# Two-layer attention and expert kernel: the expert stage as one block, its loop reordered, results scattered to the output

### What is the reference?

```python
x = x + _L0_xattn_ref(_layernorm(x), ...)      # stage 1
x = x + _L0_ffn_ref(_layernorm(x), ...)        # stage 2
x = x + _L1_xattn_ref(_layernorm(x), ...)      # stage 3
x = x + _L1_ffn_ref(_layernorm(x), ...)        # stage 4, which the change is about

def _L1_ffn_ref(hidden_states, router_w, gate_w, up_w, down_w, shared_gate_w, shared_up_w, shared_down_w):
    SEQ, BS, D, F, E = (128, 2, 256, 256, 8)
    x = hidden_states.reshape(-1, D)
    logits = x @ router_w
    expert_idx = jnp.argmax(logits, axis=-1)
    score = jax.nn.sigmoid(jnp.max(logits, axis=-1))
    xs = x * score[:, None]
    out = jnp.zeros_like(x)
    for e in range(E):
        m = (expert_idx == e)[:, None]
        xe = jnp.where(m, xs, 0.0)
        h = jax.nn.silu(xe @ gate_w[e]) * (xe @ up_w[e])
        out = out + jnp.where(m, h @ down_w[e], 0.0)
    shared = jax.nn.silu(x @ shared_gate_w) * (x @ shared_up_w) @ shared_down_w
    return (out + shared).reshape(...)
```

### What does the change do?

The expert stage becomes one block. The list is cleared in small pieces during stage 3, and its rows are one element longer: the last holds the token's number. The logits are computed with the tokens stationary, so they need no transposing back, and the transposes of tokens use twice as many PSUM banks. ScalarE scales the tokens, with a bias. `x_sb` with the shared expert's result is stored to a DRAM tensor `base`; in the loop GpSimd gathers for each tile the rows of `base` that belong to it, VectorE adds them to the `down` result, and GpSimd scatters the sum to the output. The second list, the 32 gathers after the loop and the adds after them are gone. TensorE's order in the loop is now gate and up (j+1), down (j-1), rows (j+3), hidden (j). The loops of this stage are nearly all unrolled in the program.

```diff
@@ stage 3: SyncE @@
+            for n in range(NE - T + 2):
+                clear_rows(sp, n)
             if T > 2:
                 with sp.Fori(1, T // 2) as u:
-                    load_context(sp, 2 * u, 0)
-                    load_context(sp, 2 * u + 1, 1)
+                    for i in range(2):
+                        load_context(sp, 2 * u + i, i)
+                        clear_rows(sp, NE - T + 2 * u + i)
@@ stage 4: TensorE before the shared expert @@
-            pe.wait_ge(s["c_in"], 16 * 4)
             def logits(g):
+                if g == 0:
+                    have(pe, s["router_in"], 16)
                 have(pe, s["xT_used"], KD * (g + 1))
-                have(pe, s["l_used"], g)
-                for k in range(KD):
-                    mm = pe.matmul(b_l[0:E1, :], router[:, k, :], xT[:, k, bass.ds(GTOK * g, GTOK)], ...)
-                mm.then_inc(s["lT_done"], 1)
-            def transpose_logits(g):
-                ...
+                for t in range(GT * g, GT * (g + 1)):
+                    for k in range(KD):
+                        mm = pe.matmul(logit[:, t, :], xT[:, k, t * P:(t + 1) * P], router[:, k, :], ...)
+                mm.then_inc(s["l_done"], 1)
@@ scaling: VectorE before, ScalarE after @@
-                            dve.tensor_scalar(routed[:, t, :], x_sb[:, t, :], mv[:, t, 0:1], score[:, bass.ds(t, 1)], ALU.subtract, ALU.mult).then_inc(s["scored"], 1)
+            def scale_tokens(begin, end):
+                for t in range(begin, end):
+                    if t % GT == 0 and t >= SENT:
+                        q = t // GT
+                        act.wait_ge(gone[q % QUADS], 16 * GT * (q // QUADS))
+                    act.activation(sent[:, t % SENT, 0:D], x_sb[:, t, :], ACT.Identity, bias=shift[:, t:t + 1], scale=score[:, t:t + 1]).then_inc(s["scored"], 1)
@@ SyncE @@
-            for g in range(G):
-                sp.wait_ge(s["res_done"], GT * (g + 1))
-                sp.dma_start(out_view[:, g * GT:(g + 1) * GT, :], x_sb[:, g * GT:(g + 1) * GT, :]).then_inc(s["out_done"], 16)
+            for g in range(G):
+                sp.wait_ge(s["res_done"], 2 * (g + 1))
+                sp.dma_start(base_view[:, g * GT:(g + 1) * GT, :], x_sb[:, g * GT:(g + 1) * GT, :]).then_inc(s["base_out"], 16)
+            all_sent(sp)
+            for j in range(FIRST_LOADS, NE):
+                load_rows(sp, j)
@@ TensorE's loop @@
-                if real(j - 1):
-                    down(j - 1, 1 - slot, experts % E1)
-                if real(j + 1):
-                    gate_up(j + 1, 1 - slot, experts // E1)
-                if real(j):
-                    transpose_hidden(j)
-                if real(j + 2):
-                    transpose_rows(j + 2, slot)
+                if real(j + 1):
+                    gate_up_rows(j + 1, experts // E1)
+                if real(j - 1):
+                    down_rows(j - 1, experts % E1)
+                if real(j + 3):
+                    transpose_rows(j + 3)
+                if real(j):
+                    transpose_hidden(j)
@@ VectorE, in the loop @@
+                    have(dve, e["y_done"], j)
+                    have(dve, kept_in[i], 16 * ((j - 1) // KEPT + 1))
+                    have(dve, y_out[i], 16 * ((j - 1) // KEPT))
+                    dve.tensor_tensor(y[:, i, :], b_y[(j - 1) % 2][:, 0:D], kept[:, i, :], ALU.add).then_inc(e["y_used"], 1)
@@ GpSimd @@
+            all_sent(pool)
+            for j in range(FIRST_LOADS):
+                load_rows(pool, j)
+            pool.wait_ge(s["kept_set"], 1)
+            pool.wait_ge(s["base_out"], 16 * G)
+            def gather_kept(j):
+                loaded(pool, j)
+                have(pool, e["y_used"], j - KEPT + 1)
+                pool.indirect_dma_start(kept[:, j % KEPT, :], None, base, rows_of(j), bounds_check=last_row, oob_is_err=False).then_inc(kept_in[j % KEPT], 16)
+            def scatter_rows(j):
+                have(pool, e["y_used"], j + 1)
+                pool.indirect_dma_start(out_rows, rows_of(j), y[:, j % KEPT, :], None, bounds_check=last_row, oob_is_err=False).then_inc(y_out[j % KEPT], 16)
+            for j in range(-2, NE + 1):
+                if real(j + 2):
+                    gather_kept(j + 2)
+                if real(j - 1):
+                    scatter_rows(j - 1)
-                    pool.dma_start(rows_out[bass.ds((j - 1) * P, P), :], y[:, 1 - slot, :]).then_inc(y_out[1 - slot], 16)
-            for t in range(T):
-                pool.indirect_dma_start(routed[:, t, :], None, rows_out, ...).then_inc(y_in[t // GT], 16)
```

More of the change, by code:

```diff
@@ new lines, in experts1 @@
+        router = sb("d_router", [P, KD, E1])
+        s_raw = sb("d_s_raw", [P, KD + 1, 2 * F1])
+        s_w = [sb(f"d_s_w{i}", [P, KD + 1, 2 * F1], F32R) for i in range(2)]
+        s_gu = [w[:, 0:KD, :].rearrange("p k (n f) -> p k n f", n=2) for w in s_w]
+        s_dn = [w[:, KD, :].rearrange("p (k d) -> p k d", k=KF) for w in s_w]
+        before_me = sb("d_before", [P, P])
+        ones = sb("d_ones", [P, P])
+        rank8 = sb("d_rank8", [P, E1])
+        tile_no = sb("d_tile_no", [P, NE])
@@ new lines, in experts1 @@
+        lnv = sb("d_lnv", [P, T])
+        top = sb("d_top", [P, T])
+        score = sb("d_score", [P, T])
+        shift = sb("d_shift", [P, T])
+        first = sb("d_first", [P, T])
+        pick = sb("d_pick", [P, T, E1])
+        chosen = sb("d_chosen", [P, T, E1])
+        runs = [sb(f"d_run{i}", [P, T, E1]) for i in range(2)]
+        tiles = [sb(f"d_tiles{i}", [P, E1]) for i in range(3)]
+        start = sb("d_start", [P, E1])
+        past = sb("d_past", [P, NE, E1])
+        row = sb("d_row", [P, T])
@@ new lines, in experts1 @@
+        number = sb("d_number", [P, NE])
+        packed = sb("d_packed", [P, NE + 2])
+        sg = sb("d_sg", [P, 2, GTOK])
+        hid = sb("d_hid", [P, KF, GTOK])
+        xg = [sb(f"d_xg{i}", [P, KD, GTOK], F32R) for i in range(2)]
+        hg = [sb(f"d_hg{i}", [P, KF, GTOK], F32R) for i in range(2)]
+        rT = sb("d_rT", [P, 2, KD, P])
+        esg = sb("d_esg", [P, F1])
+        ehid = sb("d_ehid", [P, F1])
+        hT = sb("d_hT", [P, KF, P])
+        kept = sb("d_kept", [P, KEPT, D])
@@ new lines, in experts1 @@
+        s = {n: sem("d_" + n) for n in names}
+        gone = [sem(f"d_gone{i}") for i in range(QUADS)]
+        names = ("rT_done", "rT_used", "gu_done", "silu_done", "h_done", "hT_done", "hT_used", "y_done", "y_used")
+        e = {n: sem("de_" + n) for n in names}
+        r_in = [sem(f"de_r_in{i}") for i in range(ROWS)]
+        FIRST_LOADS = 3
+        first_in = [sem(f"de_first_in{i}") for i in range(FIRST_LOADS)]
+        kept_in = [sem(f"de_kept_in{i}") for i in range(KEPT)]
+        y_out = [sem(f"de_y_out{i}") for i in range(KEPT)]
@@ L1839, in experts1 @@
         block = stack.enter_context(nc.Block())
-        LOADS = [(NE + 1 - i) // 2 for i in range(2)]
         def real(j):
-            return not isinstance(j, int) or 0 <= j < NE
-        def steps(eng, body):
-            first, last = 4, (NE - 3) // 2 * 2
-            for j in range(-1, first):
-                body(j, j % 2)
-            with eng.Fori(first // 2, last // 2) as u:
-                body(2 * u, 0)
-                body(2 * u + 1, 1)
-            for j in range(last, NE + 1):
-                body(j, j % 2)
+            return 0 <= j < NE
@@ L1857, in _, with all_sent @@
+        def all_sent(eng):
+            for i in range(QUADS):
+                eng.wait_ge(gone[i], 16 * GT * ((G - 1 - i) // QUADS + 1))
         @block.sync
         def _(sp):
[L1859 to L1867 removed]
@@ new lines, in logits @@
+            def logits(g):
+                if g == 0:
+                    have(pe, s["router_in"], 16)
+                have(pe, s["xT_used"], KD * (g + 1))
+                for t in range(GT * g, GT * (g + 1)):
+                    for k in range(KD):
+                        mm = pe.matmul(logit[:, t, :], xT[:, k, t * P:(t + 1) * P], router[:, k, :], start=(k == 0), stop=(k == KD - 1))
+                mm.then_inc(s["l_done"], 1)
+            transpose_tokens(0)
+            for g in range(1, G):
+                transpose_tokens(g)
+                logits(g - 1)
@@ new lines, in _, with gate_up @@
+            logits(G - 1)
+            def gate_up(g):
+                have(pe, s["xg_split"], g + 1)
+                for f in range(KF):
+                    for which, bank, used, done in ((0, b_gate[f], "silu_done", "gate_done"), (1, b_up[f], "h_done", "up_done")):
+                        have(pe, s[used], KF * (g - 1) + f + 1)
+                        m = 0
+                        for k in range(KD):
+                            for a, b in SPLITS:
+                                mm = pe.matmul(bank[:, :], s_gu[a][:, k, which, f * P:(f + 1) * P], xg[b][:, k, :], start=(m == 0), stop=(m == 3 * KD - 1))
+                                m += 1
+                        mm.then_inc(s[done], 1)
@@ new lines, in down @@
```

(192 more changed lines are left out.)

477 lines of the change are left out of this document (102 added, 375 removed).

### What did one profiled run look like?

One profiled execution on the slowest core, in us unless ns is written; L12 is line 12 of the kernel. 1 busy time (PEld: TensorE's weight loads), 2 busy tenths in 40 slices (PEclk: granted clock), 3 DMA queues, 4 the chain that ended last, 5 costly groups with the idle time before them and its releaser, 6 DMA issues. The chain is left out here.

```text
span 1996.9 us, 49472 instructions
## 1 busy us (share of the span) xinstructions
PE 1730.3 (87%) x17248; PEld 1428.5 (72%) x17249; DVE 1347.3 (67%) x3073; ACT 1178.8 (59%) x2181; POOL 913.8 (46%) x870
## 2 busy tenths in 40 slices
PE   4788888878999995899999999999999996888880
PEld 3666666655888885788888888888888883674540
DVE  5999999956344445688787888778787873752222
ACT  3777777743232223688888888888888873322220
POOL 2677767723000001566666666666666650251116
PEclk8899999978999998899999999999999998999995
DMA  5000000013000002200000000000000003022215
GB/s 155 7 6 5 5 7 5 3 48 126 1 0 0 0 0 74 70 10 4 8 8 8 8 8 8 8 8 5 7 8 8 9 5 120 21 71 64 71 61 171
DMA packets 62571, 60.31 MB, mean 30 GB/s; under 512 B 11088, under 2 KB 58320, under 8 KB 61872
## 3 DMA queue, kind: packets, MB, share of 16 engines
q1 hardware_dynamic: 57568, 46.03, 7.5%
q0 software_dynamic: 4944, 13.51, 2.0%
HBM read 40.90 MB, written 18.61 MB: 30 GB/s over the span
## 5 line engine op out<-in xcount | busy, mean ns | idle before, releaser
L1417 POOL TENSOR_TENSOR c_qk_p<-c_qk,c_zero 128x512 f16<-128x512 f32 x128 | 133.1, 1040 | 269.9 <-PE c_b_t L1203 146.3
L1298 ACT COPY c_qkT<-c_b_t 128x1024 f16<-128x1024 f16 x256 | 255.6, 999 | 0.0
L1347 DVE TENSOR_REDUCE c_ssq<-c_sq 128x4 f32<-128x512 f32 x256 | 173.5, 684 | 86.0 <-ACT c_sq L1281 82.4
L1241 PEld LDWEIGHTS c_b_out<-c_wm,c_pc 128*128 128x128 f32 x1536 | 198.0, 188 | 19.5 <-DVE c_pc L1376 5.8
L1241 PE MATMUL c_b_out<-c_wm,c_pc 128*128 128x256 f32 x1536 | 203.7, 282 | 5.1 <-DVE c_pc L1376 3.3
L1190 PE MATMUL c_b_q<-c_wq,c_xT 128*128 128x512 f32 x768 | 202.3, 400 | 0.0
L1354 DVE SCALAR_TENSOR_TENSOR c_qk<-c_b_k,c_inv,c_gain 128x128 f32<-128x128 f32 x512 | 144.1, 344 | 83.1 <-ACT c_inv L1288 83.1
L1190 PEld LDWEIGHTS c_b_q<-c_wq,c_xT 128*128 128x128 f32 x768 | 147.3, 192 | 34.8
L1232 PE MATMUL c_b_pc<-c_probT,c_ctx_z 128*128 128x128 f32 x1024 | 147.7, 288 | 9.1 <-issue 5.1
L841 ACT ACTIVATE b_sg<-b_gate 128x512 f32<-128x512 f32 x64 | 38.3, 598 | 192.0 <-PE b_gate L779 191.8
L1419 POOL TENSOR_TENSOR c_qk_p<-c_qk,c_qk_p 128x512 f16<-128x512 f32 x128 | 151.1, 1181 | 0.0
(11 more groups left out here) (288 smaller groups left out, 4509.8 us busy)
## 6 DMA issues: line engine op xcount, KB each, us to landing
d_row_in<-expert_rows_in SPq DMA_DIRECT2D x39, 128.0 KB, 2.0
expert_rows_out<-d_y POOLq DMA_DIRECT2D x39, 128.0 KB, 2.0
x_sb<-in_x SPq DMA_DIRECT2D x4, 1024.0 KB, 8.8
c_ctx_z<-in_ctx SPq DMA_DIRECT2D x64, 64.0 KB, 2.3
out<-x_sb SPq DMA_DIRECT2D x8, 512.0 KB, 3.2
expert_rows_in<-d_zeros SPq DMA_DIRECT2D x1, 2560.0 KB, 17.1
expert_rows_in<-d_zeros SPq DMA_DIRECT2D x1, 2432.0 KB, 10.7
a_ctx<-in_ctx SPq DMA_DIRECT2D x32, 64.0 KB, 1.8
```

What stands on the lines that cost most here:

```text
L1241: mm = pe.matmul(b_out[:, 0:D], pc[a][:, h, :], wm[b][:, ch.c * CH + h, :], start=(ch.c == 0 and h == 0 and m == 0), stop=(ch.c == CHUNKS ...
L1298: act.copy(qkT[:, i, :, :, :].rearrange("p a h n -> p (a h n)"), b_t[i][:, :].bitcast(F16)).then_inc(s["t_used"], 1)
L1347: dve.tensor_reduce(ssq[:, i * CH:(i + 1) * CH], sq[:, i, :].rearrange("p (h d) -> p h d", d=HD1), AX.X, ALU.add).then_inc(s["ssq_done"], 1)
L1417: pool.tensor_tensor(high[:, 0], qk[:, 0, :], zero[:, :].broadcast_to([P, CH * HD1]), ALU.add).then_inc(s["q_high"], 1)
```

### What were the times without the change?

| what | value |
|---|---|
| median of three runs | 1999.38 us |
| span of the profiled execution | 1996.9 us |
| its own matmul, VectorE, ScalarE and GpSimd busy time | 1730.3, 1347.3, 1178.8, 913.8 us |
| matmuls of stage 3 end, first transposes of stage 4 begin | 1658.3, 1667.5 us |
| first matmul of the shared expert | 1707.4 us |
| first rows loaded, last `down` matmul of the loop done | 1793.7, 1943.4 us |
| VectorE busy from 1740 to 1750 us | 10.00 us |
| GpSimd busy from 1950 to 1990 us, matmuls in the same time | 29.83 us, none |

### What did the forecast say?

Only the last 340 us were to change, in four parts with different limits, TensorE setting the loop's pace. Savings of 48, 16, 10, 3, 5 and 3 us, less 1 us for stage 3, sum to 84 us: 1915 us, range 1900 to 1938.

### Did it help?

The edit saved 3.6% of the run time.

The changed kernel took 1928.38 us (median of four runs, 1925.38 to 1930.11) against 1999.95 us for the kernel before (median of four runs, the three given above and one more), a ratio of 0.9641 with a 95% interval of 0.9627 to 0.9654. It is 71.6 us faster; 84 us were forecast. The profiled execution has a span of 1926.2 us (before 1996.9).

A forecast was written before the change was run, and what follows sets the result against it.

The forecast's parts named there:

- the loop: 39 tiles paced by TensorE: copy of hidden values runs under gate and up, 3.35 us a tile, 16 us less.
- the end of stage 3: Stage 3, ahead of the changed expert stage: the additions to it were forecast to cost 1 us.
- The tail: After the last down matmul: 53.5 us shrink to some 5 us of add, scatter and landing, 48 us less.
- The front: Transposes and logits ahead of the shared expert: a group falls from 4.2 to about 3 us, 10 us less.
- The wait for constants ahead of the front: TensorE's wait before the transposes and logits: 3 us less.
- The turn: Between shared expert and loop: a shorter way from scatter to first rows gives 3 us.
- The shared expert: Scaling on ScalarE frees VectorE of 13 us; route arithmetic still stalls TensorE, so 5 us less counted.
- The strongest way to the other side: Loop: gather, add and scatter don't overlap across tiles; about 7 us a tile, 125 us more, about 2040 us; slower 0.04.

### Why was the prediction right, and which of its terms were wrong?

The change made the kernel 71.6 us faster (1999.95 to 1928.38 us, ratio 0.9641, interval 0.9627 to 0.9654). The main causes are two, and each was shown by undoing it alone; the other parts of the change add up to the rest of some 9 us and weren't undone one by one. The results no longer go through a list that is gathered after the loop: the stretch behind the last matmul fell from 51.6 to 13.3 us, and with only that put back the kernel took 1962.8 us, 34.4 us more. And TensorE's order in the loop takes the copy of the hidden values off the path: a tile fell from 3.78 to 3.02 us and the loop from 151.5 to 123.0, and with only the order put back the loop took 151.1 us and the kernel 1956.9 us, 28.5 us more. The forecast of 1915 us, range 1900 to 1938, named both and held the time, but most of its terms were of the wrong size, and that the time fell into the range is partly luck: five terms promised 28.9 us more than came, and the loop and the end of stage 3 gave 15.7 us more than promised. Had the loop given only the 16 us forecast for it, the time would have been about 1941 us, outside the range.

- The tail: the forecast was 48 us less, from 53.5 us to 5 us for an add, a scatter and its landing; it was 38.3 us less, from 51.6 to 13.3. The start was misread: the last `down` matmul ended at 1945.35 us, not 1943.4, since the one at 1943.4 is the last on the chain of waits and one more tile follows. The add, the scatter and its landing took 3.2 us, from 1912.9 to 1916.1 us. Left out was a drain of GpSimd's queue that closes the block and took 9.29 us. It was in the trace of the kernel before too, under other work. It costs 82 ns for each transfer that GpSimd issued since the drain before it: 9290 ns for 113 transfers, 2672 ns for 32 in the kernel before, and with one more drain ahead of the loop, 6675 ns for the 81 that were left. The 78 gathers and scatters of the loop are free there (the loop is 123.0 us with them and 122.8 with plain stores in their place) and come to 6.4 us of the drain (78 x 82 ns). The Trainium skill ("VectorE: DVE Perf Modes", section "The DRAIN you can't avoid") tells of drains that the preamble and postamble leave in a profile, about 12 ns on all five engines. The drain here is not one of these: it belongs to the kernel's own block, and it took 9290 ns.
- The loop: the forecast was 3.35 us a tile and 16 us less; it was 3.02 us and 28.5 us less. The mechanism was as forecast: the wait for the copy of the hidden values, 0.5 us a tile, is gone. Mis-sized was `down`: taken at 1.13 us, its time when it starts behind a wait, it takes 0.86 us when TensorE comes to it from other matmuls. Its first weight load, 0.19 us, then runs under them. 1.72 + 0.86 + 0.22 + 0.22 us make the 3.02.
- The front: the forecast was 3 us a group, 10 us less in all; it was 5.02 us and nothing less. The count of instructions and the end of the waits were right, the speed was not, as the forecast took 0.126 us at most for each short matmul from a row at full clock and they took 0.21 us (3.42 us for 16): with tokens stationary the matmuls are 8 columns wide, and the granted clock stayed at 0.50 (1.2 GHz) from 1660 to 1700 us; in the kernel before it rose from 0.66 to 1.00 (2.4 GHz) in the same stage. With the router stationary again the clock was 0.97 to 1.00 from 1670 to 1690 us, a group took 3.28 us, the front 32.0 us, and the kernel 1923.5 us. With eight unused matmuls of 512 columns added to each group the clock was 1.00, and the same short matmuls and transposes took half their time, 2.58 us. At full clock the forecast of 3 us would have been met. In three other executions of this same front the clock rose for a group or so and fell again while TensorE did transposes and 8-column matmuls without a gap, and the front took 37.1 us. The Trainium skill ("TensorE: Matmul & The Clock Gate", section "What's actually happening") says that the throttled state is the default and that activity releases it; the traces agree with the two levels, and show that being busy in the records, 10.00 of 10.00 us, didn't release it here.
- The wait for constants ahead of the front: the forecast was 3 us less; it was 2.2.
- The turn, from the last matmul of the shared expert to the first transposes of loaded rows: the forecast was 3 us less; it was 2.4 us more. The last four tiles are scaled by ScalarE only after the last group's hidden values, their four scatters follow (1.27 us apart), and the first loads then took 3.8 us beside the stores of the base rows. With the results back in the list these stores are gone from there, and the turn was 4.5 us instead of 5.9. The scaling's place in the order wasn't tried.
- The shared expert: the forecast was 5 us less for VectorE's 13 us of scaling; it was 2.3. The tokens are multiplied in two parts, a rounded one and the rest, which VectorE computes; TensorE's waits for this rest fell as meant, by 4.8 us in this stretch, from 8.6 to 3.8:

```profile
PE d_b_x L1597 <- DVE d_xg L1710: 8.6, 6, 1.6
```

```profile
PE d_b_x L1633 <- DVE d_xg L1787: 3.8, 2, 2.2
```

(before and after, the view of waits: us in all, times, longest). Half of it, 2.5 us, was lost again, most of that in one place: one of the two waits that are left is followed by gate and up matmuls of a group that took 7.39 us instead of 5.74, in a stretch (1730 to 1740 us) with the clock at 0.83.

The strongest way to the other side, gather, add and scatter of one tile not overlapping with those of the next, didn't come about: GpSimd's scatters waited for VectorE's adds, 32.9 us in all, and those for TensorE's `down`. Both have four buffers; fewer weren't tried. The price put on this way, about 2040 us, was also too low by its own terms: 6.9 us a tile against the 3.35 us of the forecast are 138 us over 39 tiles, and some 2053 us.

Open is the end of stage 3, 2.2 us earlier in the profiled execution: it stood between 1653.5 and 1660.6 us in six profiled executions with the same stage 3 as the changed kernel, so nothing of it is put down to the change.

### What carries over to other kernels?

Price a matmul that leaves a wait by its cadence among other matmuls, not by its time behind the wait, and a matmul of few columns by the clock that it will be granted, not by the clock of the row that it replaces. Where GpSimd issues many transfers, count them: the drain at the end of its block grew with their number here, and it is hidden only while other engines still work. A gather after a loop that waits for all of it is better done in the loop, as long as the issuing engine has room: here 2.0 us of issues in 3.0 us of TensorE's work.

### What did the runs show of the hardware?

- GpSimd's drain took about 82 ns for each of its transfers, of 128 rows each, since the last drain: 2672 ns for 32, 6675 ns for 81, 9290 ns for 113. Where it began before the last issue it ended 5.87 us behind that for 71 and 8.73 us for 106. In the blocks in which GpSimd issued no transfer the drain was no such price: the longest of the changed kernel, 3.74 us from 471.8 us, ran under a GpSimd operation that ended at 475.5 us.
- TensorE can be busy for 100% of the time by its records and keep the low clock: 10.00 of 10.00 us at a granted 0.50 for stretch after stretch, with 8-column matmuls and transposes. In three other executions of the same matmuls the clock rose during them and fell again, without a gap.
- Work that isn't needed can be free: 64 added matmuls of 512 columns left the time where it was (1926.8 us against 1928.4), with the granted clock at 0.99 to 1.00 instead of 0.50.
